# Flamingo layer pair: expert tiles sorted by first row, results returned in chunks, first loads split

**Profile.** One profiled execution on the slowest core, in us unless ns is written; L12 is line 12 of the kernel. 1 busy time (PEld: TensorE's weight loads), 2 busy tenths in 40 slices (PEclk: granted clock), 3 DMA queues, 4 the chain that ended last, 5 costly groups with the idle time before them and its releaser, 6 DMA issues.

```text
span 747.1 us, 17341 instructions
## 1 busy us (share of the span) xinstructions
PE 541.6 (72%) x5563; PEld 436.3 (58%) x5563; DVE 508.7 (68%) x1637; ACT 359.6 (48%) x861; POOL 303.6 (41%) x431
## 2 busy tenths in 40 slices
PE   0789999998830129973789988988403999999950
PEld 0467777776520018861566766665302999999950
DVE  5579888887348873433899999998461556555525
ACT  0236777777723014431167767777302555555520
POOL 6212222321110037727742227557772455555540
PEclk9769999999965558995599999999656999999995
DMA  8443333232000003332455556331123222222219
GB/s 252 162 145 87 105 115 117 88 101 69 24 14 1 0 17 93 103 79 80 142 152 166 164 144 190 101 116 44 34 74 93 66 73 74 73 73 73 66 56 317
DMA packets 96088, 73.62 MB, mean 99 GB/s; under 512 B 13072, under 2 KB 89744, under 8 KB 95712
## 3 DMA queue, kind: packets, MB, share of 16 engines
q1 hardware_dynamic: 88112, 54.72, 25.0%
q0 software_dynamic: 6816, 14.10, 6.3%
q10 hardware_dynamic: 1072, 3.69, 1.5%
HBM read 43.17 MB, written 30.93 MB: 99 GB/s over the span
## 4 chain that ended last, share of the span: by engine, by line
PE 52%; DVE 16%; issue 9%; POOL 8%; DMA 5%; ACT 5%; SPq 2%; ACTq 1%; POOLq 0%; DVEq 0%
PE bank L954 13%; PE bank L944 12%; PE bank L741 7%; PE bank L888 5%; PE bank L767 5%; PE bank L755 5%; DVE MX L1100 4%; POOL dispatched L561 3%; POOL HT L557 3%; DVE PT L1300 2%; ACT OT L680 2%; PE bank L843 1%; ACT XT_HL_WR L656 1%; PE bank L812 1%; PE bank L814 1%
## 5 line engine op out<-in xcount | busy, mean ns | idle before, releaser
L625 ACT ACTIVATE PT<-bank 128x512 f32<-128x512 f32 x256 | 151.8, 598 | 94.8 <-PE bank L755 92.9
L1100 DVE TENSOR_REDUCE MX<-bank 128x4 f32<-128x512 f32 x256 | 173.0, 681 | 24.5 <-PE bank L767 23.1
L767 PE MATMUL bank<-KS,QS_N 96*128 96x128 f16 x1024 | 106.1, 230 | 14.4 <-DVE MX L1100 7.3
L595 POOL DMA_INDIRECT returned<-PT,META_ROW x78 | 75.1, 963 | 84.3 <-DVE PT L1420 72.1
L954 PE MATMUL bank<-WALL,HT 128*128 x780 | 104.4, 281 | 5.0 <-issue 1.9
L954 PEld LDWEIGHTS bank<-WALL,HT 128*128 128x128 f32 x780 | 96.8, 193 | 14.4 <-issue 12.4
L767 PEld LDWEIGHTS bank<-KS,QS_N 96*128 96x128 f16 x1024 | 79.0, 105 | 39.2 <-issue 11.1
L944 PE MATMUL bank<-XGT,XT_HL_WR 128*128 128x256 f32 (+1 forms) x468 | 100.6, 352 | 0.1
L755 PE MATMUL bank<-QS_N,KS 98*128 98x512 f16 x256 | 98.2, 389 | 2.2 <-DMA QS_N<-MH 1.7
L711 ACT ACTIVATE XGT<-bank 128x128 f32<-128x128 f32 (+1 forms) x78 | 25.8, 331 | 119.7 <-PE bank L741 119.5
L944 PEld LDWEIGHTS bank<-XGT,XT_HL_WR 128*128 128x128 f32 x468 | 79.4, 197 | 6.7 <-issue 0.3
(11 more groups left out here) (208 smaller groups left out, 917.9 us busy)
## 6 DMA issues: line engine op xcount, KB each, us to landing
spread<-XT_HL_WR SPq DMA_DIRECT2D x96, 128.0 KB
QS_N<-spread SPq DMA_DIRECT2D x128, 48.0 KB
KS<-spread SPq DMA_DIRECT2D x32, 192.0 KB
PT<-dispatched SPq DMA_DIRECT2D x39, 132.0 KB, 2.0
WALL<-in_w SPq DMA_DIRECT2D x8, 578.0 KB
CT<-in_ctx SPq DMA_DIRECT2D x32, 128.0 KB, 2.7
returned<-PT SPq DMA_DIRECT2D x39, 64.0 KB
WALL<-in_w ACTq DMA_DIRECT2D x1, 2048.0 KB, 8.6
```

The costliest lines, as they stand in the source:

```text
L595: pool.indirect_dma_start(ys[1][:, :], bass.IndirectOffsetOnAxis(ap=META_ROW[:, a.f, c:c + 1], axis=0), YS[:, a.f, c, :], None).then_inc(S ...
L625: nc.scalar.activation(PT[:, c, 4 * g:4 * g + 4, :].rearrange("p j q -> p (j q)"), ST[i % 2][:, :], ACT.Exp, scale=SCALE[layer]).then_inc( ...
L767: last = nc.tensor.matmul(MB[i % 2][:, j * P:(j + 1) * P], QS[0:96, m.r, J * g + j, c * P:(c + 1) * P], KS[0:96, m.r, g, c * P:(c + 1) * P ...
L1100: V.tensor_reduce(out=MX[:, m.u, 2 * J * g + c:2 * J * (g + 1):2], in_=MB[i % 2][:, :].rearrange("p (j k) -> p j k", j=J), op=ALU.max, axi ...
```

**Starting point.**

| what | before |
|---|---|
| time, median of 3 | 747.87 us |
| the profiled execution: time, span | 748.94 us, 747.1 us |
| busy in the span: PE, PEld, DVE, ACT, POOL | 541.6, 436.3, 508.7, 359.6, 303.6 us |
| mean granted clock of TensorE | 0.862 |
| PE busy, stretch 20 to 30 us | 5.40 us |
| PE busy, stretch 540 to 570 us | 0.51 us |
| PE busy, stretch 600 to 700 us (granted clock 1.00); DVE in it | 100.00 us; 59.32 us |
| PE busy, stretch 720 to 747 us | 0.00 us |

**Task.**

```python
def _L1_ffn_ref(x, gate_w, w1, b1, w2, b2):
    xt = x.reshape(-1, EMBED_DIM)                      # 4096 x 128
    probs = jax.nn.softmax(xt @ gate_w.T, axis=-1)
    top_w, top_i = jax.lax.top_k(probs, 2)             # 2 of 8 experts
    top_w = top_w / (top_w.sum(axis=-1, keepdims=True) + 1e-09)
    h = jnp.einsum('td,ndh->tnh', xt, w1) + b1         # hidden 512
    h = jax.nn.gelu(h, approximate=False)
    out_all = jnp.einsum('tnh,nhd->tnd', h, w2) + b2
    sel = jnp.take_along_axis(out_all, top_i[:, :, None], axis=1)
    return (sel * top_w[:, :, None]).sum(axis=1).reshape(orig_shape)
...
x = x + jnp.tanh(g_xattn[0]) * _L0_xattn_ref(_layernorm(x), ctx_1024, ctx_1024, ...)
x = x + jnp.tanh(g_ffn[0]) * _L0_ffn_ref(_layernorm(x), ...)
x = x + jnp.tanh(g_xattn[1]) * _L1_xattn_ref(_layernorm(x), ctx_1024, ...)
x = x + jnp.tanh(g_ffn[1]) * _L1_ffn_ref(_layernorm(x), ...)
```

**Change tried.** In layer 2, each tile gets a key from its first row: how many groups had been stored into its expert's region by then. The tiles are put in the order of that key, with the comparisons laid out over the 128 partitions and two visits to TensorE. A third table says for each tile how many groups its rows need, GpSimd counts the groups whose stores have landed, and SyncE loads a tile when the count is there. ScalarE writes the padding. The results come back in six chunks, the groups of batches: a chunk is loaded, added and written at fixed places behind the tiles that it needs. At the start, the loads are split, and transfers, memsets and casts are moved into slots. In the first slots of each layer the low halves are formed two maxima earlier. The core of the diff:

```diff
 GROUPS = ((0, 3), (3, 3), (6, 3), (9, 3), (12, 2), (14, 2))
 NB = 6
+NEEDED = len(GROUPS) + 1
...
         ident = const("ident")
-        LOADS = 6
+        LOADS, REST = 4, 3
         FIRST = B // 4
+        MATRICES_AT = (2, 4, 6, 8, 10, 11, 12, 13)
...
-        def tile_slots(layer, slot):
+        def tile_slots(layer, slot, ending=None):
 
             n = TILES[layer]
             for i in range(-2, n + 1):
                 slot(lambda d: Tile(layer, i + d) if 0 <= i + d < n else None)
+                if ending:
+                    ending(i)
+
+        def tiles_of_chunk(k):
+
+            return min(sum(CHUNKS[k]) * 2 * P // TILE + E - 1, TILES[1])
+
+        def chunks_at(later, i):
+
+            return [k for k in range(len(CHUNKS)) if min(tiles_of_chunk(k) - 1 + later, TILES[1]) == i]
+
+        LOAD_LATER, COMBINE_LATER, STORE_LATER = 7, 6, 11
...
-            loads = [(CONST[:, :], const_in),
-                     (X[:, 0:FIRST * D].rearrange("p (b d) -> p b d", b=FIRST), x_in[0:FIRST].rearrange("b p d -> p b d")),
-                     (WSQ[:, :, :], wsq_in), (GATES[:, :], gates_in), (WG[:, :, :], wg_in), (VEC[:, :], vec_in)]
-            assert len(loads) == LOADS
+            def load_x(b0, b1, sem):
+                sp.dma_start(X[:, b0 * D:b1 * D].rearrange("p (b d) -> p b d", b=b1 - b0), x_in[b0:b1].rearrange("b p d -> p b d")).then_inc(sem, 16)
+
+            load_x(0, 2, x_first)
+            loads = [(CONST[:, 0:P], const_in[:, 0:P]), (WSQ[:, 0:4, :], wsq_in[:, 0:4, :]), (VEC[:, :], vec_in), (GATES[:, :], gates_in)]
+            assert len(loads) == LOADS and at["ident"] == (0, P)
             for to, of in loads:
                 sp.dma_start(to, of).then_inc(loaded, 16)
+
+            def rest_of_loads(p):
+
+                if p == -3:
+                    load_x(2, FIRST, x_second)
+                    rest = [(CONST[:, P:], const_in[:, P:]), (WG[:, :, :], wg_in), (WSQ[:, 4:7, :], wsq_in[:, 4:7, :])]
+                    assert len(rest) == REST
+                    for to, of in rest:
+                        sp.dma_start(to, of).then_inc(rest_loaded, 16)
...
             def second_experts():
 
                 sp.wait_ge(tables_ready, 2)
-                for e in range(E):
-                    r = sp.value_load(CNTI[0:1, e:e + 1], min_val=0, max_val=T)
-                    sp.dma_start(xs[bass.ds(r + e * REG, TILE), :],
-                                 pads_in[e * TILE:(e + 1) * TILE, :]).then_inc(pads, 16)
-                sp.wait_ge(pads, 16 * (1 + E))
-                sp.wait_ge(scattered, 16 * B * 2)
-
                 for i in range(TILES[1]):
                     a = Tile(1, i)
                     sp.wait_ge(xg_t, a.g - 2)
                     sp.wait_ge(meta, before(i - 2))
+                    need = sp.value_load(TBL[0:1, 2, i:i + 1], min_val=1, max_val=NEEDED)
                     r = sp.value_load(TBL[0:1, 0, i:i + 1], min_val=0, max_val=E * REG + (E - 1) * TILE)
+                    sp.wait_ge(groups_done, need)
                     sp.dma_start(XG[:, a.t, :, :],
                                  xs[bass.ds(r, TILE), :].rearrange("(p c) w -> p c w", c=2)).then_inc(XGS[a.t], 16)
+                    returned(i)
+                returned(TILES[1])
+
+            def returned(i):
+
+                loads, stores = chunks_at(LOAD_LATER, i), chunks_at(STORE_LATER, i)
+                for k in range(len(CHUNKS) + 1):
+                    if k in loads:
+                        load_chunk(k)
+                    if k - 1 in stores:
+                        store_chunk(k - 1)
+
+            def load_chunk(k):
+                tiles = range(TILES[0], TILES[0] + tiles_of_chunk(k))
                 for r in range(4):
-                    sp.wait_ge(SC[r], 32 * len([g for g in range(TILES[0], TILES[0] + TILES[1]) if g % 4 == r]))
-                for k in range(4):
-                    b = slice(8 * k, 8 * k + 8)
-                    first, second = (ys[1][T * c:T * (c + 1), :].rearrange("(p b) d -> p b d", b=B) for c in range(2))
-                    sp.dma_start(N[:, b, 0:D], second[:, b, :]).then_inc(YL[k], 16)
-                    sp.dma_start(N2[:, b, 0:D], first[:, b, :]).then_inc(YL[k], 16)
-
-            pair_slots(0, attention_slot, padding)
+                    sp.wait_ge(SC[r], 32 * len([g for g in tiles if g % 4 == r]))
+                sp.wait_ge(groups_done, NEEDED)
+                b = slice(CHUNKS[k][0], sum(CHUNKS[k]))
+                first, second = (ys[1][T * c:T * (c + 1), :].rearrange("(p b) d -> p b d", b=B) for c in range(2))
+                sp.dma_start(N[:, b, 0:D], second[:, b, :]).then_inc(YL[k], 16)
+                sp.dma_start(N2[:, b, 0:D], first[:, b, :]).then_inc(YL[k], 16)
+
+            def store_chunk(k):
+                b, n = CHUNKS[k]
+                sp.wait_ge(combined, PAIRS + k + 1)
+                sp.dma_start(out[b:b + n].rearrange("b p d -> p b d"),
+                             X[:, b * D:(b + n) * D].rearrange("p (b d) -> p b d", b=n)).then_inc(stored, 16)
+
+            pair_slots(0, attention_slot, rest_of_loads)
             first_experts()
             pair_slots(1, attention_slot, matrices)
             second_experts()
-            for k in range(4):
-                sp.wait_ge(combined, PAIRS + k + 1)
-                sp.dma_start(out[8 * k:8 * k + 8].rearrange("b p d -> p b d"),
-                             X[:, 8 * k * D:(8 * k + 8) * D].rearrange("p (b d) -> p b d", b=8)).then_inc(stored, 16)
-            sp.wait_ge(stored, 64)
+            sp.wait_ge(stored, 16 * len(CHUNKS))
...
-            nc.gpsimd.memset(KS[96:98, :, :, :], SHIFT).then_inc(set_pool, 1)
+            def queries(r):
+                nc.gpsimd.memset(QS_N2[0:96, 2 * r * H * P:2 * (r + 1) * H * P].bitcast(F32), 0.0).then_inc(set_pool, 1)
+
+            nc.gpsimd.memset(EXPO[:, :], -0.5).then_inc(set_pool, 1)
             pool.wait_ge(set_pool, 1)
-            nc.gpsimd.memset(EXPO[:, :], -0.5).then_inc(set_pool, 1)
+            queries(0)
             pool.wait_ge(set_pool, 2)
-            for r in range(4):
-                nc.gpsimd.memset(QS_N2[0:96, 2 * r * H * P:2 * (r + 1) * H * P].bitcast(F32), 0.0).then_inc(set_pool, 1)
-                pool.wait_ge(set_pool, r + 3)
-            pool.wait_ge(loaded, 16 * LOADS)
...
+            def clear(p):
+
+                if p in (-3, -2, -1):
+                    pool.wait_ge(x_rstd, p + 5)
+                if p in (-3, -2):
+                    queries(p + 4)
+                    pool.wait_ge(set_pool, p + 6)
+                if p == -1:
+                    nc.gpsimd.memset(KS[96:98, :, :, :], SHIFT).then_inc(set_pool, 1)
+                    pool.wait_ge(set_pool, 5)
+                    queries(3)
+                    pool.wait_ge(set_pool, 6)
...
+            def confirm(d):
+
+                same = [Group(k) for k in range(d.k + 1) if k % 2 == d.s]
+                pool.wait_ge(SCAT[d.s], 16 * 2 * sum(g.n for g in same))
...
             def dispatch(k, b):
+                d = next(Group(i) for i in range(len(GROUPS)) if Group(i).b <= b < Group(i).b + Group(i).n)
+                if d.k and (k, b) == (0, d.b + 1):
+                    confirm(Group(d.k - 1))
                 pool.indirect_dma_start(xs[:, :], bass.IndirectOffsetOnAxis(ap=SLOT[:, k, b:b + 1], axis=0),
-                                        N[:, b, :], None).then_inc(scattered, 16)
+                                        N[:, b, :], None).then_inc(SCAT[d.s], 16)
...
             def second_experts():
+                confirm(Group(len(GROUPS) - 1))
+                pool.wait_ge(pads, 16)
+                pool.wait_ge(region_pads, 16 * E)
+                pool.sem_inc(groups_done, 1)
...
             chain = Chain(act, act_own)
             act.wait_ge(loaded, 16 * LOADS)
-            act.dma_start(X[:, FIRST * D:].rearrange("p (b d) -> p b d", b=B - FIRST),
-                          x_in[FIRST:].rearrange("b p d -> p b d")).then_inc(x_loaded, 16)
-            act.dma_start(ROWS[:, :], rows_in).then_inc(experts_loaded, 16)
-            act.dma_start(WALL[:, 0:E * WCOLS[0]], w0_in).then_inc(experts_loaded, 16)
             nc.scalar.activation(GATES[:, :], GATES[:, :], ACT.Tanh).then_inc(act_own, 1)
             chain.n = 1
+
+            def rest_of_loads(p):
+
+                if p in range(-1, 10, 2):
+                    k = (p + 1) // 2
+                    b = slice(FIRST + 4 * k, FIRST + 4 * k + 4)
+                    act.wait_ge(x_loaded, before(16 * k))
+                    act.dma_start(X[:, b.start * D:b.stop * D].rearrange("p (b d) -> p b d", b=4),
+                                  x_in[b].rearrange("b p d -> p b d")).then_inc(x_loaded, 16)
+                if p in MATRICES_AT:
+                    cols = slice(MATRICES_AT.index(p) * WCOLS[0], (MATRICES_AT.index(p) + 1) * WCOLS[0])
+                    act.dma_start(WALL[:, cols], w0_in[:, cols]).then_inc(experts_loaded, 16)
+                if p == 11:
```

(196 more changed lines are left out.)

63 lines of the change are left out of this document (23 added, 40 removed).

**Estimate beforehand.** The tensor engine was taken to bound only layer 2's 39 tiles (100.00 us busy of 100), not the three places changed. 748 - 10 - 13 - 13 + 3 = 715 us, range 705 to 727.

**Effect.** Change in run time: -3.9%.

| what | before | after |
|---|---|---|
| time, median of 10 runs each | 747.81 us (744.15 to 750.88) | 718.79 us (714.72 to 721.10) |
| ratio to the kernel before, 95% interval | | 0.9606 (0.9580 to 0.9632) |
| the profiled execution: span | 747.1 us | 716.0 us |
| busy: PE, DVE, ACT, POOL | 541.6, 508.7, 359.6, 303.6 us | 540.9, 507.1, 359.8, 305.9 us |
| mean granted clock of TensorE | 0.862 | 0.880 |

A forecast was written before the change was run, and what follows sets the result against it.

The forecast's parts named there:

- The start: Kernel start: fewer first loads waited for, other transfers issued slot by slot, statistics no longer behind the tanh; 10 us off.
- The middle: Before layer 2's first tile: tables, not all stores, set its start; tensor engine at 557 to 558; 13 us off.
- the fear that GpSimd's stores of the tokens would hold up the first results: Middle: scatters wait until GpSimd's last store has landed, 568; the ring of four covers all but 1 or 2 us.
- The tail: Behind the last tile only the last four batches remain: 3.5 us load, 1.3 adding, 2.5 store; 13 us off.
- What is given back: Loop of tiles: 2 us for all chunks, at 1.9 us VectorE each in slots about 60% busy, 1 for scatters.
- The strongest way to the other side: Loop: SyncE and VectorE wait for chunks in order; 1 us more on each of 39 tiles would give 754; slower 0.02.

**Why the prediction was right.**

The prediction was 715 us, between 705 and 727; measured were 718.8. The cause of the 29 us is that three stretches in which TensorE stood idle were cut: it did not become faster anywhere. Undone one at a time, the wait for all stores ahead of the first tile brought the time to 732.3 us, the return of all results behind the last tile to 729.4, and the old start to 727.7, that is by the ratios 12.6, 9.9 and 10.2 us. They come to 32.7 where the whole is 29.5 (1 - 0.9606, of 748); each has an interval of some 3 us either way. Between the two traces the three stretches got shorter by 9.2, 13.2 and 13.4 us, 7.0 came back, and another 2.1 us, in attention, have no shown cause.

- **The start, foretold as 10 us off.** It was 9.2 in the trace and 10.2 by the run that put the old start back (there the first product with the values came 7.7 us later, for the low halves stayed early). Of the reasons given (fewer and smaller first loads, the other transfers issued slot by slot, the statistics no longer behind the tanh of the gates) the last is a third of it: put behind the tanh again, with the loads still split, the first product with the values came at 44.30 us instead of 41.00. That the low halves of the first slots (the f16 remainders of queries and keys) matter was not in the prediction; they moved the same product by 1.5 us, and that much of the 9.2 met the forecast by luck.
- **The middle, foretold as 13 us off.** From the routing's last product to the first tile's transposes it took 27.2 us before and 13.9 after. With the first load held until every store had landed it took 27.0 again. The tables were no longer than the old ones (8.2 and 9.1 us), and the fear that GpSimd's stores of the tokens would hold up the first results did not come true: GpSimd stood idle for 5.08 us between the last of them and its first store of results, which waited for VectorE.
- **The tail, foretold as 13 us off, and as 3.5 of load, 1.3 of adding and 2.5 of store.** It fell from 27.1 to 13.65 us, with 3.7, 1.5 and 2.7.
- **What is given back, foretold as 3 us in all, is the term that was sized wrong.** It was 7.0: 1.6 before the first product of the second matrix, and 5.4 in the loop of tiles, 147.3 us instead of 141.9. The prediction read VectorE's room from its busy share: 60% busy of 3.73 us a tile leaves 1.5 us, enough for additions of 1.97 us in four places. But the rest of a slot is mostly not room. In the kernel before, VectorE's waits for TensorE's products were 37.0 us from 33 waits, 1.1 us each, and of that some 0.7 is a gap that stays when the product is there already (18.3 us in 25 gaps in the changed kernel): the room was some 0.4 us a tile, 13 us in all, an estimate from these rows. Other gaps the trace puts down to issue (12.6 us ahead of the copies of the weights alone), and those are there every tile too. With the chunks' loads in place and the additions behind the last tile, results landed later (VectorE waited 10.8 us for them instead of 0.7), which took most of the 13 us, and the loop still took 141.8 us. With four additions of 1.97 us on top the room was overdrawn, and TensorE stood idle for 3.9 us of the loop, 2.31 of them before the last tile, whose 16 products then took 2.81 us instead of 1.95 at a granted clock of 0.84.
- **The strongest way to the other side,** 1 us on each of 39 tiles because SyncE and VectorE wait for chunks in order, did not come: VectorE's only wait for a chunk's load came behind the last tile (6.3 us), and no tile's load was waited for after the second tile's. The 5.4 us, 0.14 us a tile, have the cause just told: results of tiles that landed later, and the additions.

What the chunks gain comes from loading early. With the loads in place and all additions and writes at the end the kernel took 718.4 us, the same as the whole change: inside the loop the additions cost what they save behind it.

**What to carry to other kernels.**

Read an engine's room in a loop from its waits on the engine that sets the pace, not from one minus its busy share, and take off each wait what the same gap lasts when nothing is waited for: here VectorE was 58% busy (82.14 of 141.9 us), its waits were 1.1 us a tile and not 1.5, some 0.7 of that stayed when it came late, and extra traffic took most of the rest. A wait for everything (all stores, all results) ahead of and behind a full loop is worth as much as it lasts, and the units that it can be split into are found by asking what each piece of the loop needs first. Of work brought into a full loop, test each part by itself where it can be taken out: here the loads were the whole gain.

**What the runs showed of the hardware that was not expected.**

A memset on GpSimd can hold up VectorE for its whole length. In the changed kernel's timeline, 0 to 40 us:

```profile
22.66 3.51 POOL L562 MEMSET KS<- 2x4096 f16 x1
22.93 3.39 DVE L1279 TENSOR_SCALAR XN<-X,MV,RSTD 128x128 f32<-128x128 f32 x2
...
33.76 0.60 DVE L1279 TENSOR_SCALAR XN<-X,MV,RSTD 128x128 f32<-128x128 f32 x2
```

The same two operations take 0.60 us when GpSimd is quiet; here they end at 26.32, just behind the memset's end at 26.17, and 2.8 us of the chain that ended last are lost. In all six traces with this memset in the slots they took 3.38 to 3.54 us, and in the two with it ahead of the slots 0.59 to 0.60. The memset writes two partitions only, and is longer than one of 96 partitions (1.80 us for 96x2048 f32); both write 8 KB a partition, 4096 elements here and 2048 there. In the kernel before it ran from 0.73 us on, ahead of the slots. There the memsets behind it seem to have held VectorE up as well, but off the path; timeline of the kernel before, 0 to 20 us:

```profile
4.46 7.41 POOL L502 MEMSET QS_N<- 96x2048 f32 x4
...
8.33 1.73 DVE L976 CAST BEFORE<-CONST 128x128 bf16<-128x128 f32 x1 [2.86 <-DMA VEC<-in_vec]
```

In the changed kernel, ahead of layer 1's experts and with no memset beside it, this cast took 0.19 us. The 1.73 cost nothing, for the first statistics waited until 15.16 us for the tanh. Moving the memsets into the slots put one beside an operation on the path. The Trainium skill, in "SBUF — State Buffer", section "Who interferes with whom", says that a `tensor_scalar` in a two-port mode and a GpSimd instruction share a port pair, and that whichever is first has it for the whole instruction. This trace agrees, with the 3.39 us beside 0.60.

VectorE seems to hold GpSimd up too. Timeline of the changed kernel, 615 to 627 us:

```profile
620.89 0.96 POOL L670 DMA_INDIRECT returned<-PT,META_ROW  x1 [0.30 <-issue]
...
622.66 0.95 DVE L1603 TENSOR_TENSOR QS_N<-QS_N,N 128x768 f32<-128x768 f32 x1
...
623.02 1.42 POOL L670 DMA_INDIRECT returned<-PT,META_ROW  x1 [1.18 <-DVE PT L1588]
```

Beside the first operation of each of the four additions in the loop GpSimd's issue of an indirect store took 1.42 us instead of 0.96.
